# Convolution step: residual before the taps, variance products among the narrowing products, stride moved from the write to the PSUM read

**Profile.** How to read it: one execution, slowest core, us unless ns; L and a number is a source line. 1 busy time by engine, 2 the same in 40 slices (tenths; PEclk the granted TensorE clock), 3 DMA queues, 4 the chain that set the end, 5 groups by cost and what they waited for, 6 DMA issues and landing times. The chain is left out here.

```text
span 1782.4 us, 21965 instructions
## 1 busy us (share of the span) xinstructions
PE 1387.3 (78%) x7148; PEld 982.6 (55%) x7148; DVE 1094.5 (61%) x2344; ACT 786.0 (44%) x1509; POOL 916.9 (51%) x685
## 2 busy tenths in 40 slices
PE   3599999999869994866698883787682059999993
PEld 2366666665624452545466562777682037777662
DVE  4889999997359975889233333788886213333231
ACT  0277777776457752326133322354453023333330
POOL 6756767766322221000488871004375727777877
PEclk9879999988979885996799996998896579999997
DMA  7821111111001113940455542011121135554422
GB/s 65 73 45 48 49 40 48 50 36 48 12 1 48 48 48 79 178 69 0 93 99 84 97 63 52 13 47 52 51 72 47 56 82 85 86 82 64 79 44 25
DMA packets 178464, 105.09 MB, mean 59 GB/s; under 512 B 50854, under 2 KB 166851, under 8 KB 178371
## 3 DMA queue, kind: packets, MB, share of 16 engines
q1 hardware_dynamic: 137922, 74.17, 17.2%
q0 software_dynamic: 40448, 29.78, 14.1%
HBM read 58.60 MB, written 48.12 MB: 60 GB/s over the span
## 5 line engine op out<-in xcount | busy, mean ns | idle before, releaser
L2315 POOL DMA_INDIRECT out_dram<-mo_yo,mo_ids x160 | 250.2, 1564 | 94.2 <-issue 53.4
L256 DVE SCALAR_TENSOR_TENSOR cnx_y<-top_hT,tok_cw,cnx_y 128x1012 f32<-128x1012 f32 (+2 forms) x192 | 275.7, 1475 | 6.8 <-ACT cnx_y L337 1.9
L1834 POOL DMA_INDIRECT table<-att_rows,att_sloti x128 | 128.7, 1005 | 221.5 <-DVE att_rows L2047 183.4
L2330 ACT ACTIVATE mo_hs<-mo_psh,mo_b 128x512 f32<-128x512 f32 x160 | 109.9, 687 | 188.1 <-PE mo_psh L2382 188.1
L2382 PE MATMUL mo_psh<-mo_xT,mo_w 128*128 128x512 f32 x320 | 147.2, 603 | 8.9 <-DVE mo_gw L2339 4.4
L1464 POOL DMA_INDIRECT moe_xg<-xrows,top_idx x64 | 62.0, 969 | 173.7 <-POOLq L42 150.6
L2393 PE MATMUL mo_pso<-mo_w,mo_hs 128*128 128x128 f32 x1280 | 149.6, 275 | 1.5 <-DVE mo_yo L2350 1.5
L471 PE MATMUL cnx_psw<-cnx_yn,tok_w 128*128 128x512 f32 x256 | 145.2, 696 | 3.8 <-DVE cnx_yn L266 2.1
L420 POOL TENSOR_TENSOR cnx_w2s<-tok_w,cnx_gs 128x512 f32<-128x512 f32 x64 | 114.1, 1801 | 65.2 <-DVE cnx_gs L279 65.0
L2393 PEld LDWEIGHTS mo_pso<-mo_w,mo_hs 128*128 128x128 f32 x1280 | 146.2, 192 | 2.2 <-DVE mo_yo L2350 1.7
L2346 DVE TENSOR_TENSOR mo_yo<-mo_pso,mo_b 128x512 f32<-128x512 f32 x40 | 27.7, 691 | 185.3 <-DMA out_dram<-mo_yo,mo_ids 152.3
(11 more groups left out here) (399 smaller groups left out, 3026.5 us busy)
## 6 DMA issues: line engine op xcount, KB each, us to landing
cnx_inv<-inv SPq DMA_DIRECT2D x32, 512.0 KB, 3.7
table<-sel_empty SPq DMA_DIRECT2D x8, 1370.0 KB, 24.2
mo_xg<-table SPq DMA_DIRECT2D x40, 274.0 KB, 3.1
moe_w<-L_ffn_w_dram SPq DMA_DIRECT2D x32, 256.0 KB
ybuf<-lru_ho SPq DMA_DIRECT2D x8, 512.0 KB, 3.2
xrows<-lru_x SPq DMA_DIRECT2D x8, 512.0 KB, 3.3
att_h<-ybuf SPq DMA_DIRECT2D x8, 512.0 KB, 5.0
out_dram<-att_h SPq DMA_DIRECT2D x8, 512.0 KB, 3.2
```

The costliest lines, as they stand in the source:

```text
L256: last = dve.scalar_tensor_tensor(dst[:, :, a:b], src[:, :, a + o:b + o], w["cw"][:, n // NU, t:t + 1], dst[:, :, a:b], ALU.mult, ALU.add)
L1834: pool.indirect_dma_start(table, bass.IndirectOffsetOnAxis(ap=sloti[:, m % 2, q, t:t + 1], axis=0), rows_out[:, m % 2, t, :], None).then_i ...
L2315: pool.indirect_dma_start(out, bass.IndirectOffsetOnAxis(ap=ids[:, i, t:t + 1], axis=0), yo[:, p.u, t, :], None, bounds_check=T - 1, oob_i ...
L2330: act.activation(hs[:, p.u, m, :], psh[:, m, :], ACT.Gelu, bias=b1[:, p.e, m:m + 1])\
```

**Timings so far.**

- median of three runs: 1776.57 us
- the profiled execution, its own time: 1784.15 us
- its span: 1782.4 us
- granted TensorE clock, mean of the span: 0.878
- busy over the span: TensorE, VectorE, ScalarE, GpSimd: 78%, 61%, 44%, 51%
- taps: mean, median and shortest of one (192): 1.475, 1.276 and 1.259 us
- TensorE in the step at 279.64 us: widening (first, second half), means, centring: 1.88, 1.96, 0.59, 1.98 us
- squared deviations, mean of one between 135 and 405 us: 1.954 us
- squares of one half, mean of one sequence's (eight in a step): 0.404 us
- square root (power) on GpSimd in the step at 279.64 us: 2.61 us

**Task.**

```python
def _block(x, cw, cb, lg, lb, W1, B1, gw, gb, W2, B2):
    identity = x
    h = depthwise_conv(x, cw, taps=7, padding=3) + cb
    h = _layernorm(h, lg, lb)                     # over the 128 channels
    h = gelu(h @ W1 + B1)                         # 128 -> 256
    g = sqrt(sum(h * h, axis=tokens))             # of one sequence
    h = gw * (h * g / (mean(g) + 1e-6)) + gb + h
    return identity + h @ W2 + B2                 # 256 -> 128
```

**Modification.** VectorE adds the residual of unit n-7 straight behind the norm and ahead of the taps. ScalarE squares the deviations before the two halves of the GELU squares, whose order is turned round, and its squaring reads PSUM with the stride and writes a contiguous tile, where it read contiguously and wrote with the stride. TensorE's narrowing products move from the front of the step to behind the first widening, for unit n-6 instead of n-7, and the variance products of unit n-2 are placed in four groups between them; one wait at the front covers both.

```diff
@@ VectorE
             def step(n):
                 norm(n - 4)
+                residual(n - 7)
                 taps(n, n - 1)
-                residual(n - 7)
                 scales(n - 5)
                 position(n + 2)
@@ ScalarE
             def deviations(n):
                 if there(n):
                     act.wait_ge(S["cent"], n + 1)
-                    act.activation(ysq[:, n % 2, :].rearrange("p (t q) -> p q t", t=UT), ps_c[:, :].rearrange("p (q t) -> p q t", t=UT),
+                    act.activation(ysq[:, n % 2, :].rearrange("p (t q) -> p t q", t=UT), ps_c[:, :].rearrange("p (q t) -> p t q", t=UT),
                                    ACT.Square).then_inc(S["sq"], 1)
...
             def squares(n, h):
                 if there(n):
-                    if h == 0 and n >= 2:
+                    if h == 1 and n >= 2:
                         act.wait_ge(S["g"], n - 1)
...
-                    if h == 1:
+                    if h == 0:
                         last.then_inc(S["ss"], 1)
...
                 hidden(n - 4, 0, "w0", "gelu0")
                 variances(n - 2)
                 mean_plus(n - 5)
-                squares(n - 4, 0)
                 middle(n + 1)
                 hidden(n - 4, 1, "w1", "gelu1")
+                deviations(n - 1)
                 squares(n - 4, 1)
-                deviations(n - 1)
+                squares(n - 4, 0)
@@ TensorE
-            def variances(n):
-                if there(n):
-                    pe.wait_ge(S["sq"], n + 1)
-                    for t in range(UT):
-                        last = pe.matmul(ps_st[:, t:t + 1], ysq[:, n % 2, t * P:(t + 1) * P], k["mean"][:, 0:1],
-                                         start=True, stop=True)
-                    last.then_inc(S["stat"], 1)
...
-            def narrow(n):
+            def narrow_and_variances(n, v):
+
+                if there(v):
+                    pe.wait_ge(S["sq"], v + 1)
                 if there(n):
                     pe.wait_ge(S["w2s"], n + 1)
                     if n == 0:
                         pe.wait_ge(S["hT"], NU)
                     else:
                         pe.wait_ge(S["res"], n)
-                    for b in range(UB):
+                for b in range(UB):
+                    if there(n):
                         for h in range(2):
                             last = pe.matmul(ps_out[:, b * SEQ:(b + 1) * SEQ], w2s[:, n % 2, h, b, :],
                                              gl[:, n % 3, h, b * SEQ:(b + 1) * SEQ], start=(h == 0), stop=(h == 1))
-                    last.then_inc(S["w2"], 1)
+                        if b == UB - 1:
+                            last.then_inc(S["w2"], 1)
+                    if there(v):
+                        for t in range(2 * b, 2 * b + 2):
+                            last = pe.matmul(ps_st[:, t:t + 1], ysq[:, v % 2, t * P:(t + 1) * P], k["mean"][:, 0:1],
+                                             start=True, stop=True)
+                        if b == UB - 1:
+                            last.then_inc(S["stat"], 1)
...
             def step(n):
-                narrow(n - 7)
                 widen(n - 4, 0, "w0")
-                variances(n - 2)
+                narrow_and_variances(n - 6, n - 2)
                 means(n - 5)
                 embedded(n + 2)
                 widen(n - 4, 1, "w1")
```

**Predicted.** The prediction took VectorE to bound the convolution stage at 12.29 us a step; 27 steps gaining 0.54 us each make 14.6 us, less about 1 us for the edges, giving 1763 us, range 1752 to 1777 us.

**Outcome.** New time over old: 0.9889, so faster.

| | before | after |
|---|---|---|
| median of the timed runs (four each) | 1776.68 us | 1760.97 us |
| ratio to before, 95% interval | | 0.9889 (0.986 to 0.9919) |
| the profiled execution, its own time | 1784.15 us | 1762.12 us |
| its span | 1782.4 us | 1760.4 us |
| granted TensorE clock, mean of the span | 0.878 | 0.892 |

The change is 15.7 us faster by the medians; 1763 us were predicted, with a range of 1752 to 1777 us. The two traces differ by 22.0 us, more than the medians, because the profiled execution of before took 7.5 us more than the median of its timed runs. Which part of that execution was the longer one can't be seen, since the timed runs have no trace.

The account below looks back on a forecast made before the run.

Parts of the forecast that it names:

- VectorE sets the pace, and GpSimd stretches its taps: Convolution stage: VectorE busy 11.90 of 12.29 us a step; first two taps 4.03 us instead of 2.54 beside GpSimd's weight scaling.
- One tap less is held up, 0.75 us a step: VectorE's taps: residual beside GpSimd's scaling spares one tap 0.75 us, giving 11.54 us a step, at most 20 us overall.
- TensorE won't follow because of its lowered clock, so 11.75 us a step: Convolution steps: TensorE keeps up at full clock, but its lowered clock lengthens other steps, so about 11.75 us a step.
- Interleaving the variances itself is worth little: TensorE's variance products: mixing them in should by itself be worth little; no size given.
- A cheaper squaring shortens only its own wait: ScalarE's squaring of the deviations: ScalarE has spare time, so a cheaper squaring shortens only its own wait; no size given.
- its way to end slower: Loop through TensorE, ScalarE and GpSimd: 12.64 us a step, 9.5 us more, 1786 us; chance of slower 0.09.
- The sum: Convolution stage: 27 steps of 0.54 us gain, 14.6 us, less about 1 us for the edges, giving 1763 us.

**Why the prediction was right, and where its steps failed.**

**The main cause.** VectorE set the pace of the convolution stage, with 11.90 us of work in a step of 12.29 us. The first two of its six taps took 4.03 us instead of about 2.54 us because GpSimd was scaling weights at that time. With the residual between the norm and the taps, that scaling runs beside the residual, which reads PSUM and keeps its 1.28 us; the two taps take 3.04 us, and the step becomes 11.38 us. That relief reaches the time only because two other parts of the same change keep the other engines from holding that step up: TensorE's clock stays at 1.00, and ScalarE's squaring takes 1.02 us instead of 1.95 us. Each was shown by undoing it:

| part undone in the changed kernel | steady step | clock in the stretch | ratio to before |
|---|---|---|---|
| none | 11.38 us | 1.00 | 0.9889 |
| residual behind the taps and narrowing one unit later | 12.29 us | 1.00 | 1.0049 |
| variance products in one block | 12.53 and 11.38 us in turn | 0.92 to 0.95 | 0.9994 |
| stride of the squaring back on the write | 12.53 us, some 13.71 us | 0.96 to 1.00 | 1.0119 |

No part has a gain of its own to which the others add: in the new order, with any one of the three away, nothing measurable is left.

**VectorE sets the pace, and GpSimd stretches its taps: right.** With GpSimd's scaling cut to 4 of 128 columns and nothing moved, every tap took 1.28 us and the kernel before ran at a ratio of 0.9924 (0.9895 to 0.9953). The Trainium skill, page "SBUF — State Buffer", section "SBUF: two separate sides", calls the pair of ports that VectorE and GpSimd share "an exclusive lock, not a bandwidth split", and counts a VectorE operation with two SBUF inputs among those that take it. The trace agrees: taps, with two SBUF inputs, grow from 1.27 to as much as 2.06 us, while the residual, with one input in PSUM, took 1.26 to 1.28 us before and after the change.

**One tap less is held up, 0.75 us a step: right in kind, too small.** VectorE's busy time fell by 0.98 us a step. Two taps had lost 0.75 us each; the one that is left loses 0.58 us, as the scaling is further on when the tap starts.

**TensorE won't follow because of its lowered clock, so 11.75 us a step: wrong.** The clock was carried over from the trace before. Measured, the clock stayed at 1.00 and the step was 11.38 us. At full clock TensorE needs 10.84 us, read where it ran without a gap, in the changed kernel with GpSimd's scaling cut to 4 of 128 columns. The clock hung on the step that the prediction dismissed:

**Interleaving the variances itself is worth little: wrong.** It saves TensorE no work, 5.2 us in two blocks and 5.3 us mixed. But with the sixteen one-column products in one block the clock fell in every second step, behind that block and the means, from 2.4 towards 1.2 GHz; the widening and the centring behind it took 5.58 us together instead of 3.84 us, and that step 12.53 us. Mixed among the narrowing products, there was no such fall from 135 to 450 us in the changed kernel. The Trainium skill, page "TensorE: Matmul & The Clock Gate", section "What's actually happening", says that "activity releases the throttle". The trace agrees in the direction and adds that the clock can fall while the records show hardly any gap: it fell behind 1.95 us of one-column products and 0.59 us of means.

**A cheaper squaring shortens only its own wait: wrong.** That sentence looked at ScalarE's spare time, 3 us a step, and not at the loop in which the squaring lies: centring, squaring, GELU squares, root on GpSimd, means, widening, next centring. The same prediction had added up that loop with the old squaring, 12.64 us, as its way to end slower, and had not seen that the stride in the same change takes 0.93 us out of it. With the old squaring put back the step was 12.53 us, near that sum, and the kernel slower than before. The 0.93 us cost 1.15 us a step, because the root on GpSimd is itself held up by VectorE's taps: it ends 1.49 us behind the end of the tap beside which it begins, and with the old squaring it began beside the fifth tap instead of the fourth.

**The sum.** The gain of a step was forecast as 0.54 us and measured as 0.91 us. In the traces the gain is 22.0 us, above the 13.6 us forecast; the timed medians say 15.7 us, near it. The profiled execution of before was 7.5 us longer than the median of its timed runs; so the closeness of the forecast to the medians is partly luck.

**What holds the last step at 11.38 us.** The traces speak for VectorE, which waits for no other engine in that step. The loop's parts add up to 11.38 us too, but 0.99 us of its root, which takes 2.48 us, is a wait for a tap to end, so the loop has time to spare. In the kernel with the products in one block, the root of the short steps begins 0.22 us later against the taps (4.81 instead of 4.59 us behind the first tap's start), takes 2.27 us, and ends the same 1.21 us ahead of VectorE's reciprocal; the step stays at 11.38 us. No edit tests this alone: cutting GpSimd's scaling in the changed kernel took the step to 10.84 us and the ratio to 0.9823, but it shortened the root's wait as well.

**What stays open.** ScalarE's new order and the narrowing's new place weren't undone by themselves, so their own share isn't known. Nor is it known why, with the old squaring, the clock fell behind some waits of 0.9 us and not behind others.

**What to carry to other kernels.**

When two engines hold each other up, look for an operation that reads PSUM and put it beside the other engine's work; here that was worth 0.98 us of VectorE's time a step without taking any operation away. Judge a cheaper operation by the loop that it lies in, not by its engine's idle time; add that loop up with the durations that the change itself brings, and look for a duration in it that is partly a wait for another engine, as 0.99 us of the root's 2.48 us. Keep runs of narrow products apart by putting wide ones between them, and when one part of a change makes room on the pacing engine, ask what the others need at the new pace: 12.29 us hid both a falling clock and a long squaring that 11.38 us doesn't.

**What the runs showed of the hardware that wasn't expected.**

- The granted clock depends on the order of equal work: one block of sixteen one-column passes, 0.92 to 0.95 in the steady stretch; the same passes in four groups of four between the narrowing products, 1.00, at steps of 11.38 us and at 12.29 us alike. The groups alone don't keep it there: with the old squaring, where TensorE waited 0.8 us a step on average for the root, it read 0.96 to 1.00, and where TensorE waited up to 7.6 us a step for the residual, 0.59 to 0.85.
- ScalarE's squaring of 128 by 1024 values out of PSUM took 1.95 to 1.98 us with a step of 512 bytes on the SBUF write, and 1.02 us with a step of 32 bytes on the PSUM read and a contiguous write. The Trainium skill, page "SBUF — State Buffer", section "Specifications (TRN2)", has a penalty for each crossing to another line of 16 bytes in SBUF and gives PSUM lines of 8 bytes. The trace agrees for the write; on ScalarE's read of PSUM it shows none, since the GELU's contiguous read of as many values takes 1.10 us.
- GpSimd's root over eight values for each partition, one instruction, took 1.64 us where no tap ran beside its start. Where one did, the root ended 1.49 to 1.53 us behind that tap's end, in all eight traces, with 0.11 to 1.21 us of the tap left; so it took up to 2.7 us.
